# One list of calls per engine, with the calls of a kernel's second part in a new order

**Profiler page.** How to read it: one execution, slowest core, us unless ns; L and a number is a source line. 1 busy time by engine, 2 the same in 40 slices (tenths; PEclk the granted TensorE clock), 3 DMA queues, 4 the chain that set the end, 5 groups by cost and what they waited for, 6 DMA issues and landing times.

```text
span 469.2 us, 10398 instructions
## 1 busy us (share of the span) xinstructions
PE 439.5 (94%) x3624; PEld 299.3 (64%) x3624; DVE 396.6 (85%) x1064; ACT 343.0 (73%) x655; POOL 344.1 (73%) x409
## 2 busy tenths in 40 slices
PE   4997999999899999978999998999999999999996
PEld 4754668788466666545646765576658665766664
DVE  2999899686898888899899989999989867478665
ACT  1698886755989787865798478967995776668552
POOL 2754478999665798689868996799979774477552
PEclk9998999999999999999999999999999999999999
DMA  7300101000310000000000000000000000000000
GB/s 231 116 2 28 41 0 36 2 2 6 116 54 2 2 1 1 1 2 1 1 2 1 0 2 2 1 1 1 1 18 9 1 1 22 2 1 2 24 2 22
DMA packets 7635, 8.98 MB, mean 19 GB/s; under 512 B 800, under 2 KB 5408, under 8 KB 7584
## 3 DMA queue, kind: packets, MB, share of 16 engines
q1 hardware_dynamic: 5328, 7.24, 5.0%
q10 hardware_dynamic: 2256, 1.08, 0.8%
HBM read 7.27 MB, written 1.05 MB: 18 GB/s over the span
## 4 chain that ended last, share of the span: by engine, by line
PE 68%; DVE 11%; issue 7%; ACT 6%; POOL 3%; DMA 2%; SPq 1%; DVEq 0%; POOLq 0%; ACTq 0%
PE bank L1678 11%; PE bank L1679 11%; PE bank L1682 11%; PE bank L1705 6%; PE bank L1707 6%; PE bank L1706 6%; PE bank L1835 3%; DVE x L2139 2%; DMA moe_raw<-in_moe 2%; PE bank L1221 2%; DVE b_hid L2113 2%; PE bank L1712 1%; PE bank L1253 1%; PE bank L1755 1%; ACT b_silu L1893 1%
## 5 line engine op out<-in xcount | busy, mean ns | idle before, releaser
L2411 POOL TENSOR_TENSOR b_hid_lo<-b_hid,b_hid_hi 128x512 f16<-128x512 f32 x143 | 171.3, 1210 | 47.4 <-ACT b_hid_hi L1900 45.4
L1893 ACT ACTIVATE b_silu<-bank 128x512 f32<-128x512 f32 x144 | 85.8, 597 | 47.4 <-PE bank L1682 46.8
L2113 DVE SCALAR_TENSOR_TENSOR b_hid<-bank,b_silu 128x512 f32<-128x512 f32 x144 | 97.4, 685 | 27.2 <-ACT b_silu L1893 18.2
L1678 PE MATMUL bank<-x_hi,wsplit 128*128 128x512 f16 x284 | 107.7, 379 | 3.2 <-DVE b_hid L2113 2.9
L1682 PE MATMUL bank<-x_lo,wsplit 128*128 128x512 f16 x284 | 107.6, 379 | 0.0
L1679 PE MATMUL bank<-x_hi,wsplit 128*128 128x512 f16 x284 | 107.6, 379 | 0.0
L1705 PE MATMUL bank<-wsplit,b_hid_hi 128*128 128x128 f16 x576 | 100.1, 219 | 4.7 <-DVE x L2139 4.5
L1900 ACT CAST b_hid_hi<-b_hid 128x512 f16<-128x512 f32 x144 | 88.1, 612 | 19.3 <-DVE b_hid L2113 18.3
L1707 PE MATMUL bank<-wsplit,b_hid_lo 128*128 128x128 f16 x576 | 100.1, 219 | 0.0
L1706 PE MATMUL bank<-wsplit,b_hid_hi 128*128 128x128 f16 x576 | 100.1, 219 | 0.0
L2139 DVE SCALAR_TENSOR_TENSOR x<-bank,b_w_branch,x 128x128 f32<-128x128 f32 x256 | 71.5, 340 | 8.0 <-PE bank L1707 7.7
(11 more groups left out here) (278 smaller groups left out, 880.7 us busy)
## 6 DMA issues: line engine op xcount, KB each, us to landing
moe_raw<-in_moe SPq DMA_DIRECT2D x9, 384.0 KB, 3.3
x<-in_x ACTq DMA_DIRECT2D x4, 256.0 KB, 9.7
normT<-in_xT SPq DMA_DIRECT2D x4, 256.0 KB, 6.4
out<-x SPq DMA_DIRECT2D x3, 256.0 KB, 2.3
wzx<-in_wzx SPq DMA_DIRECT2D x1, 386.0 KB, 8.7
b_w_rkvo<-in_w_rkvo SPq DMA_DIRECT2D x1, 256.0 KB, 3.0
b_w_fk<-in_w_fk SPq DMA_DIRECT2D x1, 256.0 KB, 2.9
b_w_fv<-in_w_fv SPq DMA_DIRECT2D x1, 256.0 KB, 4.0
```

Source lines behind the costliest of these rows:

```text
L1678: nc.tensor.matmul(dst, hi, x_hi[:, q % 2, :], start=True, stop=False)
L1893: nc.scalar.activation(silu[:, 2 * (u % 2) + blk, :], gate_ps[blk][:, :], ACT.Silu, scale=GU_UNSCALE).then_inc(silu_ready, 1)
L2113: nc.vector.scalar_tensor_tensor(hid[:, 2 * (u % 2) + blk, :], up_ps[blk][:, :], GU_UNSCALE * H_SCALE, silu[:, 2 * (u % 2) + blk, :], ALU. ...
L2411: nc.gpsimd.tensor_tensor(hid_lo[:, slot, :], hid[:, 2 * (u % 2) + blk, :], hid_hi[:, slot, :], ALU.subtract).then_inc(lo_ready, 1)
```

**Starting point.**

| what | value |
|---|---|
| median of 3 executions | 470.51 us (470.07 to 470.59) |
| profiled execution, span from first to last instruction | 469.2 us |
| its mean granted TensorE clock (share of full) | 0.996 |
| TensorE matmuls busy (PE) | 439.5 us, 94% |
| VectorE busy (DVE) | 396.6 us, 85% |
| ScalarE busy (ACT) | 343.0 us, 73% |
| GpSimd busy (POOL) | 344.1 us, 73% |
| chain of work that ended last | PE 68%, DVE 11%, issue 7%, ACT 6%, POOL 3% |

**Reference program.**

```python
x = L0_attn_a_x
x = x + _L0_attn_a_ref(_layernorm(x), ...)     # Mamba: projections, conv, chunked state scan, gate
x = x + _L0_ffn_ref(_layernorm(x), ...)        # 8 routed experts (top 2) and a shared one
x = x + _L0_attn_b_ref(_layernorm(x), ...)     # RWKV: layer norms, time mixing, channel mixing
x = x + _L0_ffn_ref(_layernorm(x), ...)        # the same experts again

def _L0_ffn_ref(hidden_states, gate_w, w_gate, w_up, w_down, ws_gate, ws_up, ws_down):
    ...
    for e in range(E):
        hid = jax.nn.silu(x @ w_gate[e]) * (x @ w_up[e])
        y = y + w_per_expert[:, e:e + 1] * (hid @ w_down[e])
    shared = jax.nn.silu(x @ ws_gate) * (x @ ws_up) @ ws_down
    return (y + shared).reshape(b, s, h)
```

**Modification.** The two phase functions become functions that only define the calls of each engine and hand them back (`front_programs`, `body_programs`). A new function, `programs`, writes out for each engine one straight list of calls: those of the first part in their old order, and behind them all calls of the second part in a new order. The loops and the `beside` tables go. The bodies of the calls stay, but for waits that some of them get so that they do not rely on the old order any more. No operation is added or removed. Cut to its core (whitespace left out):

```diff
-def phase_body(core, io, lns, moe_x):
+def body_programs(core, io, lns, moe_x, ctx):
...
             def gate_up(u, blk):
...
-                if FRONT_SPLITS <= u < BRANCHES and blk == 0:
+            if u < FRONT_SPLITS and blk == 0:
+                pe.wait_ge(core.moe_lo, u + 1)
+            elif u < BRANCHES and blk == 0:
                     pe.wait_ge(split_lo, u - FRONT_SPLITS + 1)
...
-            for u in range(UNITS + 2):
-                if u < UNITS:
-                    if u:
-                        gate_up(u, 0)
-                    beside(u, 0)
-                    if u:
-                        gate_up(u, 1)
-                    beside(u, 1)
-                if u >= 2:
-                    down(u - 2)
-                if u < UNITS:
-                    beside(u, 2)
...
             def high_x(q):
                 act.wait_ge(x_turned, q)
+            if q > 1:
+                act.wait_ge(x_lo_ready, q - 1)
                 nc.scalar.mul(normT[:, 0:SEQ], ps_t[:, :], X_SCALE).then_inc(normT_ready, 1)
+            if q > 1:
+                act.wait_ge(up_made, 2 * BRANCHES * (q - 1))
...
-                for q in range(8):
-                    if here == ((0, 2), (8, 2), (18, 2), (27, 2), (36, 2), (45, 2), (54, 1), (62, 2))[q]:
-                        route_exp(q)
-                for q in range(1):
-                    if here == ((6, 2),)[q]:
-                        decay(q)
...
-            for u in range(UNITS):
-                beside(u, 0)
-                gate(u, 0)
-                beside(u, 1)
-                if u:
-                    high(u - 1, 1)
-                gate(u, 1)
-                beside(u, 2)
-                high(u, 0)
-                beside(u, 3)
-            high(UNITS - 1, 1)
...
-            for u in range(UNITS + 3):
-                if u == UNITS:
-                    last_low()
-                if u >= 3:
-                    add(u - 3)
-                if u < UNITS:
-                    beside(u, 0)
-                    hidden(u, 0)
-                    beside(u, 1)
-                    hidden(u, 1)
-                    beside(u, 2)
...
+def programs(core, front_part, body_part):
...
+    @core.block.vector
+    def _(dve):
+        front, body = front_part.vector(dve), body_part.vector(dve)
...
+        body.hidden(23, 0)
+        body.hidden(23, 1)
+        body.join(0)
+        body.stats_channel(0)
+        body.means_channel(0)
+        body.add(21)
+        body.hidden(24, 0)
+        body.share(1, 0)
+        body.share(1, 1)
+        body.hidden(24, 1)
+        body.scan_max(1)
+        body.add(22)
...
+    @core.block.scalar
+    def _(act):
...
+        body.gate(8, 1)
+        body.decay(0)
+        body.high(7, 1)
+        body.high(8, 0)
+        body.route_exp(1)
+        body.gate(9, 0)
+        body.gate(9, 1)
+        body.high(8, 1)
+        body.high(9, 0)
+        body.gate(10, 0)
+        body.gate(10, 1)
+        body.high(9, 1)
+        body.high(10, 0)
+        body.high(10, 1)
...
+    @core.block.tensor
+    def _(pe):
...
+        body.gate_up(21, 1)
+        body.down(19)
+        body.gate_up(22, 0)
+        body.gate_up(22, 1)
+        body.gate_up(23, 0)
+        body.down(20)
+        body.gate_up(23, 1)
+        body.output(0)
+        body.down(21)
+        body.turn_h(1)
...
```

More of the change, by code:

```diff
@@ L32 @@
 HIDDEN = 512
+SLOTS = 2 * SEQS
+UNITS = SLOTS * BRANCHES
 EPS = 1e-5
@@ L109, in col, with front_programs @@
     return core.cols[:, a:a + n]
-def phase_mamba(core, io, shared):
+class Shared:
+    pass
+def front_programs(core, io, shared, ctx):
     nc = core.nc
@@ L138, in phase_mamba @@
     SKIP_ADDED = (2, 3, 4, 5, 6, 7, 10, 11, 12, 13, 14, 15)
[L140 to L262, removed]
@@ new lines, in sb, with sem @@
+    def sb(name, shape, dt=F32):
+        return ctx.enter_context(nc.sbuf_tensor(name, shape, dt))
+    def sem(name):
+        return core.semaphore("a_" + name)
+    wq = sb("wq", [P, P])
+    wq_c = sb("wq_c", [P, P])
+    centre = sb("centre", [P, P])
+    wzx = sb("wzx", [P, ZDT + CONV_BLOCKS * P])
+    rope = sb("rope", [P, 2, TPS, ROPE])
+    norm = shared.norm
+    normT = sb("normT", [P, TOKENS])
+    stats = sb("stats", [P, TILES, 6])
+    mv = sb("mv", [P, TILES, 2])
+    veps = sb("veps", [P, TILES])
@@ new lines, in front_programs @@
+    qeps = sb("qeps", [P, TILES])
+    rstd = sb("rstd", [P, TILES])
+    ssq = sb("ssq", [P, TILES])
+    ssq_eps = sb("ssq_eps", [P, TILES])
+    rms = sb("rms", [P, TILES])
+    sq_junk = sb("sq_junk", [P, P])
+    v = sb("dt_in", [P, TILES, HEADS])
+    e = sb("dt_exp", [P, TILES, HEADS])
+    dt = sb("dt", [P, TILES, HEADS])
+    ea = sb("ea", [P, HEADS])
+    adt = sb("adt", [P, 2, PARTS, HALF, HEADS])
+    decays = sb("decays", [P, 3, TILES, HEADS])
+    wdec = sb("wdec", [P, TILES, HEADS])
@@ new lines, in front_programs @@
+    mix = sb("mix", [P, 2, HEADS, P])
+    state = sb("state", [P, SEQS, INNER])
+    y_off = sb("y_off", [P, 2, INNER])
+    y = sb("y", [P, 2, INNER])
+    g = sb("g", [P, 2, INNER + 1])
+    g_junk = sb("g_junk", [P, INNER + 1])
+    ssq2 = sb("ssq2", [P, TILES])
+    rms2 = sb("rms2", [P, TILES])
+    gT = sb("gT", [P, 2, 2, P])
+    w_gated = sb("w_gated", [P, 2, P])
+    x, q, xbc, sz, xtok = core.x, shared.q, shared.xbc, shared.sz, shared.xtok
+    turned = (xtok[:, TURNED_IN:, :].rearrange("p i d -> p (i d)")[:, 0:4 * SEQ]
+              .rearrange("p (r w t) -> p r w t", r=2, w=2))
@@ new lines, in front_programs, with cb_ps, seg_ps, y_ps @@
+    banks = core.banks
+    wq_ps, q_ps, hT_ps, conv_ps, z_ps, tok_ps = banks[0], (banks[4], banks[2], banks[0]), banks[6], (banks[1], banks[5]), banks[3], banks[7]
+    dt_ps, cum_ps, st_ps, turn_ps = banks[2], banks[6], banks[3], banks[7]
+    cumT_ps = banks[0]
+    def cb_ps(n):
+        return banks[3 if n == NU - 1 else 2][:, 0:P]
+    def seg_ps(n):
+        return banks[1 if n >= HALF and n % 2 else 0]
+    def y_ps(n):
+        return banks[5 if n >= HALF and n % 2 else 4]
+    def out_ps(n):
+        return banks[7 if n >= SECOND_OUT and n % 2 else 6]
@@ new lines, in front_programs @@
+    x_in = [sem(f"x_in{s}") for s in range(SEQS)]
+    xT_in = [sem("xT_in0")] + x_in[1:]
+    x_landed = [16] + [32] * (SEQS - 1)
+    wq_made, wq_ready = sem("wq_made"), sem("wq_c")
+    wq_in, wzx_in, rope_in = sem("wq_in"), sem("wzx_in"), sem("rope_in")
+    veps_ready, xn_turned = sem("veps"), sem("xn_turned")
+    q_made, q_roped, q_ready, ssq_ready = sem("q_made"), sem("q_roped"), sem("q_ready"), sem("ssq")
+    h0_ready, h_ready, h_turned, hT_ready = sem("h0"), sem("h"), sem("h_turned"), sem("hT")
@@ new lines, in front_programs, with heads, per_head, moe_pair @@
+    moe_hi, moe_lo = sem("moe_hi"), sem("moe_lo")
+    core.moe_lo = moe_lo
+    dve_step, pool_step = sem("dve_step"), sem("pool_step")
+    def heads(ap):
+        return ap.rearrange("p (h d) -> p h d", h=HEADS)
+    def per_head(ap):
+        return ap.unsqueeze(2).broadcast_to([P, HEADS, HDIM])
+    def moe_pair(e, half):
+        return core.wsplit[:, e].rearrange("p (m f) n -> p m f n", f=2)[:, :, half, :]
+    def tile_of(n):
+        c, s = units[n]
+        return TPS * s + c
+    pieces = [(0, 0, 2), (0, 2, 4)] + [(s, 0, TPS) for s in range(1, SEQS)]
@@ L263, in _, with pieces_of, piece_of_tile, sync @@
+    def pieces_of(count):
+        return sum(s < count for s, _, _ in pieces)
+    def piece_of_tile(i):
+        return next(k for k, (s, a, b) in enumerate(pieces) if TPS * s + a <= i < TPS * s + b)
+    block = core.block
+    def sync(sp):
+        def load_inputs():
             sp.dma_start(wq[:], io["wq"]).then_inc(wq_in, 16)
@@ new lines, in new_state @@
+                link(nc.vector.tensor_tensor(heads(state[:, s, :]), heads(state[:, s, :]),
+                                             per_head(decays[:, 2, tile_of(n), :]), ALU.mult))
+            dve.wait_ge(st_made, k + 1)
+            if c:
+                nc.vector.tensor_tensor(state[:, s, :], state[:, s, :], st_ps[:, 0:INNER],
+                                        ALU.add).then_inc(st_ready, 1)
+            else:
+                nc.vector.tensor_copy(state[:, s, :], st_ps[:, 0:INNER]).then_inc(st_ready, 1)
@@ new lines, in carried_part, with carried_early, joining @@
+        def carried_part(n):
+            dve.wait_ge(carried, carried_no[n] + 1)
+            dve.wait_ge(dt_act, DECAYS)
+            return nc.vector.tensor_tensor(heads(y_off[:, n % 2, :]), heads(y_ps(n)[:, INNER:2 * INNER]),
+                                           per_head(decays[:, 0, tile_of(n), :]), ALU.mult)
+        def carried_early(n):
+            carried_part(n).then_inc(off_ready, 1)
+        def joining(n):
+            c, s = units[n]
+            ps = y_ps(n)
+            dve.wait_ge(y_made, n + 1)
+            if n in SKIP_ADDED:
+                dve.wait_ge(skip_added, SKIP_ADDED.index(n) + 1)
+            elif c:
+                link(carried_part(n))
+            if n >= 2:
```

(182 more changed lines are left out.)

4995 lines of the change are left out of this document (3051 added, 1944 removed).

**Predicted.** TensorE sets the second part's pace nearly everywhere, alternating with VectorE from 200 to 320 us. About 6 of 10.7 us of TensorE's waits recovered, nothing in the first part: 470.5 - 6.0 = 464.5 us, between 458.0 and 472.5.

**Outcome.** Change in run time: -0.79%.

The changed kernel takes 465.91 us (465.42 to 467.17), the kernel before 470.29 us beside it: ratio 0.9921, 95% interval 0.9900 to 0.9942, so 2.7 to 4.7 us less; the two medians lie 4.4 us apart. The forecast was 464.5 us. One execution in four of two kernels among the experiments (950 and 2560 us) lies far above the other three and counts in none of the ratios.

What follows compares the result with a forecast made beforehand.

Steps and rivals of the forecast that it cites:

- That VectorE and TensorE take turns as the limit there: Second part, 200 to 320 us: VectorE, busy 113.4 of 120 us, alternates with TensorE, busy 111.6, as the limit.
- a cap on the gain: Same 120 us: VectorE has only 6.6 idle us, and the list moves little of its work to other units.
- That a late add no longer holds TensorE, because `down` may fall back a unit: Where VectorE is crowded: `down` falls back a unit, so TensorE's 4.5 us wait for the previous unit's add can go.
- the prediction's example: Around units 22 and 23: no `down` beside `gate_up(22)`, and `down(20)` only behind `gate_up(23, 0)`.
- the other three terms: TensorE's waits behind the join: 2.9 us for `hidden`, 1.6 us for the time-mixing's operands, 1.7 us unattributed.
- About 6 of 10.7 us recovered: Second part: about 6 of TensorE's 10.7 us of waits behind the join are recovered; none in the first part.
- The four waits that the sum named: TensorE behind the join: add 4.5, `hidden` 2.9, time-mixing's operands 1.6, unattributed 1.7 us; 10.7 us in all.
- Nothing for ScalarE's table: `decay` and `route_exp(1)` between the same gates save one of nine Silu reloads (1.28 us); counted as nothing, ScalarE not limiting.
- The rival, 7 us of new waits from lists that miss the true durations: Lists off by 0.1 us in each of 72 units: 7 us new waits, about 474 us; chance of slower 0.26.

**Why the direction was right and the mechanism only half.**

**The main cause.** The new lists let TensorE stand still for less time while VectorE is crowded: in the 120 us that begin 80 us into the second part, TensorE's idle time falls from 8.4 to 3.6 us. In the 140 us behind, 2.7 us of it are given back. The second part takes 347.2 instead of 351.0 us, the kernel 0.79% less. With the old order written in the new form the ratio was 0.9998, so nothing but the order did it. And no part of the order that was tried alone brought the whole gain. The first sequence's end of time mixing moved alone cost 0.8%, three calls of TensorE 1.05%, `down` half a unit later on TensorE 7.4%, the unit loop put back under the new side calls 6.2%; the new lists up to unit 25 alone and the new lists from there on alone each came out 0.2% above the kernel before, and the new lists up to unit 43 gained 0.36%. Some of these losses are TensorE's clock, which fell to half behind the new waits (3.4 us in the first two, worth an estimated 1.7 us); without it the first two still have more waits than the kernel before, 13.3 and 14.7 us against 11.8. So the order of one engine, or of one passage, does not carry the gain by itself. Which of the moves are needed is not shown.

**That VectorE and TensorE take turns as the limit there: right.** VectorE is busy 113.4 of the 120 us before and 114.8 after, the most of all engines beside TensorE. The prediction read this as a cap on the gain, and the trace fits: VectorE got only 1.4 us more work done in the stretch while TensorE got 4.8 us more, and TensorE gave 2.7 us back behind it. With the new order up to unit 43 and the old order behind, TensorE again gave back part of its lead, which fits work put off; that the seam between the orders had no share in it is not shown.

**That a late add no longer holds TensorE, because `down` may fall back a unit: wrong.** This step carried the largest term, 4.5 us. TensorE's waits for adds are 4.2 us after, and they are not the same waits. The three longest before come at `down(17)`, `down(18)` and `down(26)`:

```profile
197.02 0.22 PE L1705 MATMUL bank<-wsplit,b_hid_hi 128*128 128x128 f16 x1 [0.98 <-DVE x L2139]
202.35 0.22 PE L1705 MATMUL bank<-wsplit,b_hid_hi 128*128 128x128 f16 x1 [1.25 <-DVE x L2139]
247.21 0.22 PE L1705 MATMUL bank<-wsplit,b_hid_hi 128*128 128x128 f16 x1 [1.23 <-DVE x L2139]
```

After, the same three calls, and behind them `down(43)`:

```profile
194.15 0.22 PE L1264 MATMUL bank<-wsplit,b_hid_hi 128*128 128x128 f16 x1 [0.30 <-DVE x L1620]
198.76 0.22 PE L1264 MATMUL bank<-wsplit,b_hid_hi 128*128 128x128 f16 x1 [0.52 <-DVE x L1620]
236.99 0.22 PE L1264 MATMUL bank<-wsplit,b_hid_hi 128*128 128x128 f16 x1 [0.94 <-DVE x L1620]
334.38 0.22 PE L1264 MATMUL bank<-wsplit,b_hid_hi 128*128 128x128 f16 x1 [1.67 <-DVE x L1620]
```

The three waits shrank although the new list has these calls not later but earlier, by half a unit, half a unit and a whole unit. The 1.67 us at `down(43)` are new, and a `down` that fell back is part of them: `down(42)` stands a unit later than before, shortly ahead of `down(43)`, and VectorE has routing calls and a `hidden` ahead of its add. At `down(20)`, the prediction's example, TensorE had waited for no add. Making `down` later by itself did cut the waits for adds to 1.1 us, but it moved the time into VectorE's waits for `down` (24.0 us from 175 to 350 us) and took 504.4 us. What shrank in sum in the changed kernel are the other three terms: the operands of the time mixing 1.6 to nothing, `output` 1.7 to 0.2, `hidden` 2.9 to 1.6 us, 4.4 us together.

Part of how that was done can be read in VectorE's timeline, where the first sequence's division stands. Before:

```profile
205.22 0.68 DVE L2131 SCALAR_TENSOR_TENSOR x<-bank,x 128x512 f32<-128x512 f32 x1
205.82 3.36 DVE L2263 RECIPROCAL bank<-b_den 128x256 f32<-128x256 f32 x2
209.09 0.67 DVE L2113 SCALAR_TENSOR_TENSOR b_hid<-bank,b_silu 128x512 f32<-128x512 f32 x1
209.68 1.39 DVE L2268 SCALAR_TENSOR_TENSOR b_num<-b_e_r,b_num 128x512 f32<-128x512 f32 x1
```

After:

```profile
202.86 1.75 DVE L1778 RECIPROCAL bank<-b_den 128x256 f32<-128x256 f32 x1
205.15 0.69 DVE L1594 SCALAR_TENSOR_TENSOR b_hid<-bank,b_silu 128x512 f32<-128x512 f32 x1 [0.54 <-ACT b_silu L1418]
205.76 1.75 DVE L1778 RECIPROCAL bank<-b_den 128x256 f32<-128x256 f32 x1
207.42 1.26 DVE L1594 SCALAR_TENSOR_TENSOR b_hid<-bank,b_silu 128x512 f32<-128x512 f32 x2
```

Before, two reciprocals (3.36 us together) stand between an add and `hidden`, and TensorE idles 0.8 us for `hidden`, then 1.25 us in `output`, which its list has right there, and 0.8 us for `hidden` once more 7 us later. After, `hidden` stands between the reciprocals, and `output` comes a unit later. Of the three waits there are left 0.7 us for `hidden` and 0.2 us in `output`. That these moves are not enough was measured: made alone, with the rest of the order old, they cut the waits named, and TensorE then waited 2.6 us for GpSimd, whose list had two `affine` calls and a numerator ahead of the `low` that was due. The changed kernel has that `low` between the `affine` calls.

**About 6 of 10.7 us recovered: too much in sum, for want of a term for new waits.** The four waits that the sum named fell from 10.7 to 6.0 us (4.2 + 1.6 + 0.2), by 4.7 us. The sum of all of TensorE's waits fell by 3.0 us only, from 11.8 to 8.8, for new ones came up (1.0 us in a transpose, 0.8 us in the channel mixing and smaller ones). The second part got 3.8 us shorter; the medians lie 4.4 us apart. Taken place by place, about 4.5 us of the 8.8 us stand where no wait stood before, 2.3 us of them for adds, and of the 10.7 us some 7 us went (an estimate from the two traces). The 6 us were not too many for what the new order removes; the term for what it adds was missing. That the forecast still came within 1.4 us of the measured time is in part luck, for its largest term did not come true.

**Nothing for ScalarE's table: right to leave out.** The Silu table is loaded 8 times instead of 9, at 1283 ns each. The Trainium skill, "ScalarE: Activation LUTs", section "What ACT_TABLE_LOAD costs", gives about 1283 ns for the load itself; this trace agrees, with a mean of 1283 ns before and after. With that reload one load of another table went: the whole kernel has 29 table loads before and 27 after. The two calls that were put together, `decay` and `route_exp(1)`, stand in the first 80 us of the second part, where TensorE's idle time was 1.6 us before and 1.5 us after, so the saved loads can be worth 0.2 us there at most.

**The rival, 7 us of new waits from lists that miss the true durations: it came to about 4.5 us** here, by the same count place by place, and more than that of the old waits went. How near it lies was seen whenever a part of the lists was changed without the rest: 8.8 us of waits became 35.2 with the unit loop put back, and 11.8 us became 38.7 with `down` later.

**What to carry to other kernels.**

When engines run long lists in order and hand small pieces to one another, do not price the order of one engine by itself: each of the three changes made here to TensorE's list alone cost time, 1.05% to 23%, because a call moved on one engine is held by, or holds, its partners on the others. Lay out all lists together and change them together. Before calling a wait curable by moving a call later, look whether the new list moves it later at all. Before forecasting that a wait goes away, look for the engine that would be late next at that spot (here GpSimd's `low` behind VectorE's `hidden`), and put a term for new waits into the sum. To judge gains of this size, compare the stretch that the change touches, counted from a common instruction, and not whole spans.

**What was not expected of the hardware.**

TensorE's clock fell to half for 3.4 us in the first part of one execution and not of another, although the work there stands in the same order and TensorE was about equally busy in the 5 us in which the fall began (3.25 and 3.28 us of 40 to 45 us). Over all profiled executions, with the first part's calls the same in all, the first part took 115.9 to 116.6 us in the seven where the clock stayed up in it, 117.9 to 118.2 us in the three where it fell for 3.4 us, and 118.9 us in the one where it fell for 6.8 us. The kernel's old order written as lists showed spans of 467.1 to 468.1 us in the executions whose mean granted clock was 1.0, and of 468.8 and 470.3 us at 0.996 and 0.993. The widest gap, 3.2 us, is nearly as much as the 3.8 us under study, and is why the second part was compared by itself.

The second part is not free of it either. With three calls moved on TensorE alone, with the first sequence's end of time mixing moved alone and with the new order up to unit 25 alone, the clock fell for 3.4 us within 1.5 us behind a wait of TensorE of 2.15, 2.6 and 1.8 us. Such a wait then cost an estimated 1.7 us more than its own length. Behind the 1.67 us wait at `down(43)` in the changed kernel the clock stayed at 1.0.
